# Remainders in two passes, reciprocals and evictions in another order, and a weight load in four pieces, in a two-attention stretch of a Flamingo-style stack

### What is the reference?

```python
def _L0_xattn_ref(latents, context, Wq, Wk, Wv, Wo):
    hidden_states = jnp.concatenate([context, latents], axis=1)
    q = (latents @ Wq).reshape(b, q_len, N_KV_HEADS, N_GROUPS, HEAD_DIM)
    k = (hidden_states @ Wk).reshape(b, kv_len, N_KV_HEADS, HEAD_DIM)
    v = (hidden_states @ Wv).reshape(b, kv_len, N_KV_HEADS, HEAD_DIM)
    scores = jnp.einsum('bqhgd,bkhd->bhgqk', q, k) * scale
    attn = jax.nn.softmax(scores.astype(jnp.float32), axis=-1).astype(q.dtype)
    out = jnp.einsum('bhgqk,bkhd->bqhgd', attn, v)
    return out.reshape(b, q_len, N_HEADS * HEAD_DIM) @ Wo
...
x = x + jnp.tanh(g_xattn[0]) * _L0_xattn_ref(_layernorm(x), ctx_4096, ...)
x = x + jnp.tanh(g_ffn[0]) * _L0_ffn_ref(_layernorm(x), ...)
x = x + jnp.tanh(g_xattn[1]) * _L1_xattn_ref(_layernorm(x), ctx_4096, ...)
...
```

### What was edited?

The remainder of each item, one VectorE instruction over 768 columns, becomes two, over 512 and over 256, and TensorE waits for each ahead of the matmuls that write that bank; the transposing DMA waits for both. VectorE's reciprocal stands right behind the remainder of the item before, ahead of the output parts and of the evictions. Additions of output products (O) go ahead of the maximum, as value evictions do already, and so does the query eviction that frees bank 4 in the step of a value scale. One 1 MB load of layer 2's query weights, late in the second attention, is issued as four pieces, one a step.

```diff
--- before.py
+++ after.py
@@ -172,8 +172,8 @@
                 used[b] = self.place[j]
         self.soon = {}
         for (_, _, before_it), (n, inner_jobs, _) in zip(self.steps, self.steps[1:]):
-            taken = [self.bank[j] for j in inner_jobs]
-            self.soon[n] = [j for j in before_it if j[0] == "V" or (j[0] == "Q" and self.bank[j] in taken)]
+            taken = [self.bank[j] for j in inner_jobs] + ([4] if n in self.scale_steps else [])
+            self.soon[n] = [j for j in before_it if j[0] in "OV" or (j[0] == "Q" and self.bank[j] in taken)]
         self.hi_place = {j: i + 1 for i, j in enumerate(j for j in order if j[0] != "O")}
 
 
@@ -223,6 +223,7 @@
         count.update({n: self.items for n in ("scores", "nmax", "exps", "rden", "half", "low")})
         count.update({n: self.pairs for n in ("pv", "oT_hi", "oT")})
         count.update({"pT0": 16 * self.pairs, "pT1": 16 * self.pairs, "vs_dve": 3 * kv // 2, "vs_pe": 2 * kv // 2})
+        count["low"] *= 2
         self.before = before.after if before else dict.fromkeys(count, 0)
         self.after = {n: self.before[n] + count[n] for n in count}
         self.scale_group = before.scale_group + before.kv // 2 if before else 0
@@ -603,6 +604,10 @@
             if A.before[name] + n > 0:
                 engine.wait_ge(sem(f"att_{name}"), A.before[name] + n)
 
+        def low_done(A, m, pieces):
+
+            return 2 * m + pieces
+
         def att_sp(sp, A, u, between=None):
 
             def load_weights(n):
@@ -640,7 +645,7 @@
                 w, h, part = entry
                 if A is A1 and entry == ("o", 14, 0):
                     sp.wait_ge(sem("w3_done"), 4 * A1.stored)
-                    att2_early_sp(sp, l2wq_raw, "l2_wq")
+                    pieces.extend(range(KT))
                 if j >= 2:
                     att_wait(sp, A, "split", j - 1)
                 else:
@@ -663,7 +668,7 @@
             def turn(m):
 
                 q = m // 2
-                att_wait(sp, A, "low", m + 1)
+                att_wait(sp, A, "low", low_done(A, m, 2))
                 att_wait(sp, A, f"pT{m % 2}", 16 * q)
                 if q >= 3:
                     att_wait(sp, A, "pv", q - 2)
@@ -671,9 +676,12 @@
                                        p16[:, m % 3].rearrange("p a c -> p (a c)")
                                        ).then_inc(sem(f"att_pT{m % 2}"), 16)
 
+            pieces = []
             for n in range(-1, A.items + 1):
                 if 1 <= n:
                     turn(n - 1)
+                if pieces:
+                    att2_early_sp(sp, l2wq_raw, "l2_wq", pieces.pop(0))
                 for j, entry in A.load_at.get(n, []):
                     load(j, entry)
                 if n in A.store_at:
@@ -856,9 +864,11 @@
                 if n % (RT * A.g) == 2:
                     wait("w", A.place["K", group, 1])
                 if n >= 2:
-                    wait("low", n - 1)
+                    wait("low", low_done(A, n - 2, 1))
                 sc = ps[:, 2 * (n % 2):2 * (n % 2) + 2, :].rearrange("p a c -> p (a c)")
                 for lo, hi in ((0, 512), (512, S)):
+                    if n >= 2 and lo:
+                        wait("low", low_done(A, n - 2, 2))
                     if n == 0 and lo and A is A1:
                         wait("w", A.place["K", 0, 2])
                     for qp, kp in PAIRS:
@@ -1151,8 +1161,10 @@
 
             def remainders(m):
                 wait("half", m + 1)
-                nc.vector.scalar_tensor_tensor(p16[:, m % 3, LO], score_banks(m), rden[:, m % 32:m % 32 + 1],
-                                               p16[:, m % 3, HI], ALU.mult, ALU.subtract).then_inc(sem("att_low"), 1)
+                for lo, hi in ((0, 512), (512, S)):
+                    nc.vector.scalar_tensor_tensor(p16[:, m % 3, LO, lo:hi], score_banks(m)[:, lo:hi],
+                                                   rden[:, m % 32:m % 32 + 1], p16[:, m % 3, HI, lo:hi], ALU.mult,
+                                                   ALU.subtract).then_inc(sem("att_low"), 1)
 
             def outputs(q):
                 h, b = divmod(q, B)
@@ -1173,15 +1185,13 @@
                     value_scale_spread(0)
                 elif 1 <= n <= A.items:
                     remainders(n - 1)
+                if n < A.items:
+                    denominator(n)
                 if n >= LAG + 2 and (n - LAG) % 2 == 0:
                     outputs((n - LAG - 2) // 2)
-                if n == 1:
-                    denominator(n)
                 for what in ended:
                     if what not in soon:
                         job(what)
-                if 1 < n < A.items or n == 0:
-                    denominator(n)
                 for what in inner:
                     job(what)
                 ended = end
@@ -1426,12 +1436,16 @@
                 ln_row_dve(v, 4, r, sem("added"), 1 * RT + r + 1)
 
 
-        def att2_early_sp(sp, to, name):
-
-            sp.dma_start(to[:], t[name].rearrange("(k p) n -> p k n", p=P)).then_inc(sem(name), 16)
+        def att2_early_sp(sp, to, name, k=None):
+
+            given = t[name].rearrange("(k p) n -> p k n", p=P)
+            if k is None:
+                sp.dma_start(to[:], given).then_inc(sem(name), 16)
+            else:
+                sp.dma_start(to[:, k], given[:, k]).then_inc(sem(name), 16)
 
         def att2_split_hi_pool(g, w, given, name):
-            g.wait_ge(sem(name), 16)
+            g.wait_ge(sem(name), 16 * KT if name == "l2_wq" else 16)
             nc.gpsimd.tensor_tensor(w[:, HI], given[:], one[:].unsqueeze(2).to_broadcast(given.shape),
                                     ALU.mult).then_inc(sem("l2_w_hi"), 1)
```

### What did one profiled run look like?

One profiled execution on the slowest core, in us unless ns is written; L12 is line 12 of the kernel. 1 busy time (PEld: TensorE's weight loads), 2 busy tenths in 40 slices (PEclk: granted clock), 3 DMA queues, 4 the chain that ended last, 5 costly groups with the idle time before them and its releaser, 6 DMA issues.

```text
span 1281.5 us, 19372 instructions
## 1 busy us (share of the span) xinstructions
PE 1195.7 (93%) x7154; PEld 936.0 (73%) x7154; DVE 895.8 (70%) x1684; ACT 637.4 (50%) x1046; POOL 517.3 (40%) x385
## 2 busy tenths in 40 slices
PE   6999999989999999989989899997899998999986
PEld 5878888868888777777878779886775444777733
DVE  6688789866798898765577856885457773543287
ACT  3566556634566455621454634564236778223252
POOL 5136364725245477344151714232635001355211
PEclk9999999999999999989989989998999999999999
DMA  5588779955689587830476935877213000572000
GB/s 189 111 157 170 148 159 171 201 95 115 135 158 189 116 177 143 153 107 21 95 161 112 206 76 118 157 132 147 61 63 82 1 1 2 158 170 75 1 1 33
DMA packets 356188, 146.38 MB, mean 114 GB/s; under 512 B 327744, under 2 KB 334048, under 8 KB 356096
## 3 DMA queue, kind: packets, MB, share of 16 engines
q1 hardware_dynamic: 356096, 145.15, 53.7%
HBM read 57.17 MB, written 5.37 MB: 49 GB/s over the span
## 4 chain that ended last, share of the span: by engine, by line
PE 35%; DVE 9%; issue 2%; ACT 2%; POOL 1%; DMA 1%; SPq 0%; DVEq 0%; ACTq 0%; POOLq 0%
PE ps L865 5%; PE ps L2001 5%; PE ps L1567 3%; PE ps L1593 3%; PE ps L893 3%; PE ps L834 3%; PE ps L2014 2%; DVE p L1154 2%; DVE rows_and_turned L1141 2%; PE ps L819 1%; PE ps L1549 1%; PE ps L810 1%; PE ps L1578 1%; PE ps L1501 1%; PE ps L1529 1%
## 5 line engine op out<-in xcount | busy, mean ns | idle before, releaser
L865 PE MATMUL ps<-kT,qT 128*128 128x512 f32 (+3 forms) x1152 | 240.4, 344 | 30.9 <-DVE p L1154 27.6
L865 PEld LDWEIGHTS ps<-kT,qT 128*128 128x128 f32 (+1 forms) x1152 | 200.6, 191 | 87.5 <-DVE p L1154 31.5
L989 ACT ACTIVATE ps<-ps,rows_and_turned 128x768 f32<-128x768 f32 x192 | 168.0, 875 | 182.9 <-DVE rows_and_turned L1141 182.9
L997 ACT ACTIVATE p<-ps,rows_and_turned 128x768 f16<-128x768 f32 x192 | 173.0, 901 | 166.6 <-ACT ps L989 101.0
L1141 DVE TENSOR_REDUCE rows_and_turned<-ps 128x1 f32<-128x768 f32 x192 | 183.3, 955 | 96.8 <-PE ps L865 96.8
L893 PE MATMUL ps<-pT,vv 128*128 128x256 f16 (+1 forms) x1728 | 228.2, 279 | 10.7 <-DMA pT<-p 7.0
L1154 DVE SCALAR_TENSOR_TENSOR p<-ps,rows_and_turned,p 128x768 f16<-128x768 f32 x192 | 193.5, 1008 | 7.2 <-ACT p L997 7.2
L893 PEld LDWEIGHTS ps<-pT,vv 128*128 128x128 f16 (+1 forms) x1728 | 171.6, 109 | 32.2 <-issue 14.2
L728 POOL TENSOR_TENSOR wo<-raw,one 128x512 fp32r<-128x512 f32 (+1 forms) x48 | 50.4, 1051 | 239.4 <-PE ps L834 217.7
L819 PE MATMUL ps<-xT,wq 128*128 128x512 f32 x528 | 144.5, 409 | 0.0
L834 PE MATMUL ps<-wo,oT 128*128 128x512 f32 (+1 forms) x396 | 115.4, 417 | 2.5 <-DVE x L1037 2.5
(11 more groups left out here) (277 smaller groups left out, 1913.4 us busy)
## 6 DMA issues: line engine op xcount, KB each, us to landing
raw<-in_l_wq SPq DMA_DIRECT2D x44, 256.0 KB, 3.4
f2raw<-in_f_w SPq DMA_DIRECT2D x11, 776.0 KB, 4.8
rows_and_turned<-in_m_w SPq DMA_DIRECT2D x11, 768.0 KB, 5.6
raw<-in_l_wo SPq DMA_DIRECT2D x32, 256.0 KB, 3.3
pT<-p SPq DMA_TRANSPOSE x192, 3.7
raw<-in_l_wo SPq DMA_DIRECT2D x16, 192.0 KB, 3.3
w3gu<-rows_and_turned SPq DMA_DIRECT2D x11, 256.0 KB, 2.8
ctxraw<-in_ctxT SPq DMA_DIRECT2D x2, 1024.0 KB, 7.5
```

Source lines behind the costliest of these rows:

```text
L865: last = nc.tensor.matmul(sc[:, lo:hi], query(A, h, qp)[:, r * P:(r + 1) * P], keys(A, h // A.g)[0:hd, kp, b, lo:hi], start=(qp, kp) == PA ...
L989: nc.scalar.activation(score_banks(n), score_banks(n), ACT.Exp, bias=nmax[:, n % 32:n % 32 + 1], accum_out=rsum[:, n % 32:n % 32 + 1]).the ...
L997: nc.scalar.activation(p16[:, n % 3, HI], score_banks(n), ACT.Copy, scale=rden[:, n % 32:n % 32 + 1]).then_inc(sem("att_half"), 1)
```

### How long did it take before?

| what | before |
|---|---|
| median of 3 runs | 1286.23 us (1279.98 to 1286.91) |
| profiled execution: time, span | 1283.27 us, 1281.5 us |
| PE, DVE, ACT, POOL busy | 93%, 70%, 50%, 40% of the span |
| scores, L865 PE | 240.4 us busy, 30.9 us idle before |
| maximum, L1141 DVE | 183.3 us busy, x192 |
| remainder, L1154 DVE | 193.5 us busy, x192 |

### What did the forecast say?

The matrix engine, 90 to 99% busy in both attentions, was taken as the bound, with only its idle time to win. Gains of 7 + 7 + 3.5 + 1.5 - 3 = 16 us out of 1286 us gave 1270 us, range 1256 to 1284 us.

### Did it help?

New time over old: 0.9848, so faster.

| | before | after |
|---|---|---|
| median | 1286.57 us (1279.98 to 1288.29, 4 runs) | 1265.11 us (1264.0 to 1268.82, 4 runs) |
| ratio | | 0.9848, 95% interval 0.9808 to 0.9888 |
| profiled execution: span, mean granted clock | 1281.5 us, 0.984 | 1263.3 us, 0.993 |

The kernel is 21.5 us faster. The page of the changed kernel: the span, TensorE's busy time, and the scores.

A forecast was written before the change was run, and what follows sets the result against it.

The forecast's parts named there:

- the one for the split: Waits of scores for the remainder: first bank free about 0.26 us sooner, over some 26 waits, gives about 7 us.
- the cost of the second pass: VectorE's remainder: 0.21 us more per item, 40 us over 192 items, mostly in idle time; 3 us come back as waits.
- the query eviction: Value-scale transposes: the eviction ahead of maximum and remainder takes 3 to 4 us off their 6.3 us wait.
- the load: End of the second attention: the weight load in four pieces is worth 1 or 2 us.
- the term for reciprocals and additions: Where VectorE is behind, moving both ahead brings halves forward by 0.3 to 0.7 us: about 7 us more.
- The strongest way to the other side: VectorE, 85% busy in heavy steps, falls behind and stops the matrix engine: about 1292 us; slower given 0.07.

### Why was the prediction right, and where it was not?

The forecast was 1270 us with a range of 1256 to 1284 us, and faster by over 0.5% with a chance of 0.78; the kernel went from 1286.57 to 1265.11 us, a ratio of 0.9848. The direction and the range were right. Of the five terms of the sum the one for the split was right, the cost of the second pass was of the size of a loss that came from something else, the terms for the query eviction and the load were too small, and the term for reciprocals and additions had the wrong sign. That a sum of 16 us came within 6 us of the measured 21.5 us is in part luck: a term of 7 us that did not come was made up for by two small terms, of 5 us together, that were worth 10.8 us.

**The main cause.** The order of VectorE's evictions in the two steps, one in each attention, in which TensorE turns maxima through PSUM bank 4 to make the scale for the values. Before, TensorE stood 3.31 and 3.01 us ahead of that transpose, because the eviction of the queries from bank 4 came behind the maximum and the remainder, and soon after it waited 1.65 and 0.84 us for an addition to x. The clock was granted at half, 1.2 GHz, behind the long wait: six output matmuls took 2.88 us instead of 1.63 us. With the eviction and the additions ahead of the maximum, the eight items around the two scales take 39.6 us instead of 51.8 us: 12.1 us of the 18.2 us between the profiled spans. With the eviction alone back in its late place the kernel took 1271.16 us, with the additions alone back 1268.74 us, against 1265.11 us; and the kernel before with nothing but the early eviction and the load in pieces took 1272.52 us, 14.1 us of the 21.5 us, with 8.0 us of it in the eight items and 4.6 us in three items at the end of the second attention.

**The query eviction, forecast at 3 to 4 us: mis-sized.** The wait did fall by 2.9 us (6.3 to 3.4 us in all), as forecast, but the term counted idle time only. With the eviction alone in its late place the median was 6.1 us longer and the eight items 9.4 us, and matmuls at half clock behind a wait of 4.24 us make 2.8 of the 5.2 us at the first scale. The prediction gave the half clock no term.

**The load in four pieces, forecast at 1 or 2 us: mis-sized.** With the whole 1 MB load the kernel took 1269.85 us, 4.7 us more. The first transpose behind the load landed 7.1 us after its issue, against 5.2 us behind a quarter of the load, TensorE waited 3.37 us, and the nine matmuls behind took 2.13 instead of 1.15 us.

**The split, forecast at 7 us: right.** The prediction held that the first bank comes free 0.26 us sooner after each remainder. With the remainder in one pass again and all else kept, the kernel took 1271.23 us, 6.1 us more. The light steps, where maximum, remainder and scores follow each other without slack, went from 3.29 to 3.03 us, the 0.26 us that the durations gave. The picture of shrinking waits holds too, though the totals hide it: TensorE's waits for the remainder add up to 27.6 us in 26 waits before and 27.4 us in 36 after, but 32.3 us in 41 with one pass and the rest of the change, and 24.3 us in 25 with two passes and the reciprocals in their old place. The split took 4.9 us off the waits and the moved reciprocals put 3.1 us on. One part of the split's worth was not foreseen: a stretch at half clock near 650 us, which costs 2.1 us, was there in all three profiled kernels with one pass and in none of the five with two.

**Reciprocals and additions ahead, forecast together at 7 us: this is the step that failed.** The prediction held that earlier halves bring the remainders forward where VectorE is behind. With the reciprocals alone put back late the kernel took 1259.24 us, 5.9 us less: their move is a loss. In heavy steps, in which VectorE also evicts, adds or quantises, its own order is the limit (busy 21.6 us of 22.0 us from 81.5 us on), and the halves were not what it waited for. In the step that was followed, the two small instructions (a scaling of the sum and the reciprocal) stand where they expose 0.26 us of waits that they used to fill: 0.09 us for the sum of the exponentials, and 0.17 us between an eviction and the addition that waits for it. Some 20 other steps of items 4 to 60 lose about 0.1 us. The additions ahead were worth 3.6 us by the medians, 1268.74 us with them alone put back late against 1265.11 us. In the profiled executions they gave 6.7 us in the eight items around the value scales, and other stretches gave about half of that back, among them one where only the kernel with early additions ran at half clock. By these two separate runs the two moves together cost 2.3 us, where 7 us of gain were forecast.

**The second pass, forecast to cost 3 us of 40 us more VectorE time.** VectorE's busy time rose by 37.8 us (895.8 to 933.6 us), and the two long stretches of mostly heavy steps did become 3.2 us longer: 1.6 us from the maximum of item 4 to that of item 60, and 1.6 us from 68 to 124. This is close, but the runs put it down to the reciprocals and not to the second pass: with the reciprocals late and the split kept, both stretches are shorter than before (206.3 and 222.1, against 207.7 and 223.0 us). Cutting one remainder in two cost 741 + 474 - 1008 = 207 ns. The Trainium skill ("VectorE: DVE Perf Modes", section "The TRN2 errata — SBUF-src ops pay a fixed extra latency per instruction") gives a VectorE instruction from PSUM to SBUF a fixed term of 120 cycles at 0.96 GHz beside its elements, an estimate of 125 ns for each cut. The trace agrees that there is a fixed cost, but has 207 ns for it in this instruction, and the measurement decides.

The strongest way to the other side, that 40 us more of VectorE stop TensorE, did not come. The 1292 us that the prediction gave it do not follow from its own terms: half of 40 us, less the forecast gains of 19 us, ends at 1287 us.

What stays open: the five parts put back one by one sum to 6.1 + 4.7 + 6.1 + 3.6 - 5.9 = 14.6 us, and the whole change is 21.5 us. Parts share waits and half-clock stretches, so that one kept part hides another; no run separates how much. The profiled executions differ by 18.2 us and the medians by 21.5 us, and the other 3.3 us are not located; eight later executions of the kernel before took 1278.44 to 1287.7 us, the fastest at a granted clock of 0.985 and the slowest at 0.977, so part of any difference between two executions is the clock. The medians themselves are certain only to 1 or 2 us, and the 3.6 us of the additions, where single executions overlap, are the least certain.

### What carries over to other kernels?

Look for the few steps with a long wait of a saturated matrix engine before tuning what happens in every step: price such a wait at its length plus the matmuls that ran at half clock behind it, by the rows there. When a total of waits does not move, see whether two parts of the change move it against each other. A small instruction between two dependent ones of an in-order engine may be free where it stands because it fills their wait; moving it ahead "to be early" needs somebody who waits for its result. A large load on the queue that carries transposes for which TensorE soon waits can be worth cutting into pieces between them: here it was 4.7 us.

### What did the runs show of the hardware?

In the kernel before, the granted clock was near half (0.57, 0.51 and 0.53 in the stretches behind them) after waits of 3.31, 3.01 and 3.49 us; in the changed kernel it stayed at full after 1.97 and 1.47 us at the same two value scales. It is not the one long wait alone: before, scores at 651 us took 2.29 us instead of 1.31 us in a run of light steps with waits of 1.70 and 0.38 us. Where such a stretch falls also differs with no cause in the code near it: with the 1 MB load whole, which is the same program up to there, the wait was 1.98 us, the granted clock was 0.58 from 263 to 267 us, and items 60 to 64 took 21.2 us against 19.8 us in the changed kernel. A difference of 1.4 us in a few items of one execution can thus be the clock alone.

A plain load ahead of transposes on the same queue delays their landing: 3.8 us from issue to landing ahead of the 1 MB load, 7.1 and 5.6 us for the two behind it, and 5.2 and 4.9 us behind the first two quarters of it.

The sum of the waits for the remainder stayed (27.6 and 27.4 us) while the kernel became 21.5 us faster: the total of the largest wait is no measure of what a change gained.
